# A new order of all stages in an eight-core kernel of two hybrid layers, with 44 idle products in place of 64

**Profiler page.** One profiled execution on the slowest core, in us unless ns is written; L12 is line 12 of the kernel. 1 busy time (PEld: TensorE's weight loads), 2 busy tenths in 40 slices (PEclk: granted clock), 3 DMA queues, 4 the chain that ended last, 5 costly groups with the idle time before them and its releaser, 6 DMA issues.

```text
span 213.3 us, 4020 instructions; the slowest of 8 cores (212.4 to 213.3 us)
## 1 busy us (share of the span) xinstructions
PE 200.6 (94%) x1539; PEld 137.4 (64%) x1539; DVE 114.3 (54%) x212; ACT 112.0 (53%) x200; POOL 51.2 (24%) x63
## 2 busy tenths in 40 slices
PE   8999999999999999999998999799998799999993
PEld 3767477766776766566564767446856556667993
DVE  1447017548735267140731583461499998995622
ACT  2153663452363825847165417206599998993230
POOL 5820591000000000000000500620017957911400
PEclk9999999999999999999999999999999999999999
DMA  5999633348675000000043000490000001001000
GB/s 100 294 325 309 130 38 42 37 73 175 213 220 176 14 3 0 3 0 3 3 99 98 0 3 0 109 270 22 0 0 0 5 0 49 0 2 51 0 3 25
DMA packets 20931, 15.42 MB, mean 72 GB/s; under 512 B 14344, under 2 KB 17288, under 8 KB 20912
## 3 DMA queue, kind: packets, MB, share of 16 engines
q1 hardware_dynamic: 20912, 15.16, 27.5%
HBM read 13.98 MB, written 0.92 MB: 70 GB/s over the span
## 4 chain that ended last, share of the span: by engine, by line
PE 83%; DVE 5%; ACT 5%; issue 3%; POOL 2%; POOLq 0%; ACTq 0%; DVEq 0%
PE strips L835 11%; PE strips L801 11%; PE attn_out L849 6%; PE ps L1001 5%; PE ps L1057 5%; PE ps L822 5%; PE attn_out L630 3%; PE strips L639 3%; ACT probs L1155 3%; PE ps L736 3%; PE ps L1071 3%; PE ps L747 2%; PE ps L639 2%; PE attn_out L1071 2%; PE ps L873 2%
## 5 line engine op out<-in xcount | busy, mean ns | idle before, releaser
L1155 ACT ACTIVATE probs<-strips 128x1024 f32<-128x1024 f32 x32 | 31.9, 1022 | 15.7 <-PE strips L835 15.3
L1376 DVE TENSOR_REDUCE row_max_B<-strips 128x4 f32<-128x1024 f32 x24 | 28.8, 1222 | 20.1 <-PE strips L801 19.8
L835 PE MATMUL strips<-q_heads_b,k_heads_b 32*128 32x256 f32 x192 | 23.5, 399 | 0.1
L1685 POOL TENSOR_TENSOR rstd_wo<-veps_wo,half_neg 128x2 f32<-128x2 f32 x1 | 0.7, 725 | 87.1 <-DVE veps_wo L1346 87.1
L801 PE MATMUL strips<-k_heads_b,q_heads_b 32*128 32x256 f32 x192 | 20.2, 399 | 1.0 <-DVE row_max_B L1376 0.7
L835 PEld LDWEIGHTS strips<-q_heads_b,k_heads_b 32*128 32x128 f32 x192 | 15.5, 184 | 3.8 <-issue 0.6
L1729 POOL TENSOR_TENSOR hb<-nt,e_k 128x1024 f32<-128x1024 f32 x5 | 11.7, 2355 | 19.4 <-DVE e_k L1505 15.6
L801 PEld LDWEIGHTS strips<-k_heads_b,q_heads_b 32*128 32x128 f32 x192 | 12.9, 184 | 5.2 <-issue 2.2
L1376 DVE TENSOR_REDUCE row_max_A<-strips 128x4 f32<-128x1024 f32 x8 | 9.8, 1226 | 10.0 <-PE strips L801 9.5
L1239 ACT ACTIVATE strips<-wmq,side_pack 128x255 f32<-128x255 f32 x32 | 13.2, 476 | 0.0
L849 PE MATMUL attn_out<-probs,vb 128*32 128x256 f32 x192 | 12.6, 385 | 0.6 <-ACT probs L1155 0.4
(11 more groups left out here) (335 smaller groups left out, 410.6 us busy)
## 6 DMA issues: line engine op xcount, KB each, us to landing
pos<-t_scr SPq DMA_DIRECT2D x16, 192.0 KB
w_e<-in_w_e SPq DMA_DIRECT2D x8, 256.0 KB, 7.3
probs<-in_w_e SPq DMA_DIRECT2D x8, 256.0 KB, 4.8
pack_room<-in_b_pack SPq DMA_DIRECT2D x2, 640.0 KB, 10.3
hb<-in_b_pack SPq DMA_DIRECT2D x2, 640.0 KB, 13.1
work<-in_b_pack SPq DMA_DIRECT2D x1, 640.0 KB, 8.3
side_pack<-in_side SPq DMA_DIRECT2D x1, 528.0 KB
t_scr<-table_row SPq DMA_DIRECT2D x16, 32.0 KB, 3.3
```

Of the source, the lines that this page charges most:

```text
L835: mm = pe.matmul(o[:, (2 * h + kc) * L:(2 * h + kc + 1) * L], head_of(k_heads, kind, u, h, kc * P, P), head_of(q_heads, kind, u, h, 0, L), ...
L1155: act.activation(heads.rearrange("p h a b -> p (h a b)"), strip_half(b, "score", kind, u), ACT.Exp).then_inc(s_exp, 1)
L1376: dve.tensor_reduce(out=top.rearrange("p q h -> p h q"), in_=strip_half(b, "max", kind, u).rearrange("p (h q t) -> p h q t", h=UNIT, q=HAL ...
```

**Starting point.**

- time, median of 3 runs: 217.07 us (216.72 to 217.1)
- span of the profiled execution: 213.3 us (212.4 to 213.3 over the cores)
- TensorE busy, share of the span: 200.6 us, 94%
- VectorE busy: 114.3 us, 54%
- ScalarE busy: 112.0 us, 53%
- GpSimd busy: 51.2 us, 24%
- share of the chain that ended last: PE 83%, DVE 5%, ACT 5%, issue 3%
- granted TensorE clock: 1.00 on all cores
- read from HBM: 13.98 MB

**Computes.**

```python
xn = _layernorm(x)
# A: one encoder block, 16 heads of 8, with a bias by relative position
# B: six attention nodes in a row, 8 heads of 16
x = x + _L0_attn_ref(xn, ...) + _L0_ffn_ref(xn, ...)
xn = _layernorm(x)
# a Mamba block (a scan over 256 steps, 16 states, 256 channels) with its feed-forward part
# 8 experts, of which each token takes the best 2, all computed densely
x = x + _L1_attn_ref(xn, ...) + _L1_ffn_ref(xn, ...)
return x

# the node loop of B: node c needs node c-1
for c in range(6):
    n = min(c + 1, 5); s = c - n
    q = ew[c, 0] * (nodes[c - 1] @ We[eq] + be[eq])
    k = ew[c, 1] * (nodes[s] @ We[ek] + be[ek])
    v = ew[c, 2] * (nodes[s + n // 2] @ We[ev] + be[ev])
    nodes[c] = act_w[c] * _mha(q, k, v, Wq[c], Wk[c], Wv[c], Wo[c]) + q
```

**Modification.** The list is written anew: the same 412 entries, in another order on all engines, with 44 idle products asked for in place of 64. The string that hands out PSUM banks follows the new order. No function changes. The first lines, and those from node 5's end to the scans (lines that the text doesn't speak of are left out):

```diff
 SCHEDULE = """
-warm prep_t prep_stats prep_apply a_stack.0 fold_k.0 a_write fold_q.0 fold_v.0 k.0 q.0 aproj max.B.0 top.B.0 top.B.1 w_down.0 top.B.2 max.B.1 v.0
-fold_k.1 top.B.3 prep_root max.B.2 rows.B.1 max.B.3 exp.B.0 pads score.B.0 fold_k.2 fold_q.1 rows.B.3 exp.B.1 score.B.1 late.0 score.B.2+1 score.B.3
-values.B.0.0 scaled.0 exp.B.2 exp.B.3 values.B.0.1 out.B.0 table post_b.0 fold_q.2 ctx.0+2 node.0 k.1 add.0 q.1 fold_q.3 max.B.4 a_stack.1 top.B.4
-v_read t_rows.0 max.B.5 top.B.5 t_rows.1 k.2 fold_q.4 max.B.6 rows.B.5 top.B.6 fold_v.1 exp.B.4 max.B.7 score.B.4 top.B.7 fold_v.2 fold_k.3 rows.B.7+1
...
-score.B.23 exp.B.23 values.B.5.0 values.B.5.1 att ff_apply post_b.5+2 out.B.5 end_y ctx.5 node.5 end_apply z_t+27 o_read expert.0+3 end_x expert.1+3
-end_root inproj xc late.2 bcdt+2 n0_stats n1_apply dtend conv bc soft n0_root expert.2+1 dtx expert.3+2 state.0 state.1+2 decay.0 state.2+1 expert.4
-spread_c.0+2 decay.1 expert.5 expert.6 expert.7+1 scan.0 w_up.3 w_down.3 w_up.4 mix.0 state.3+1 spread_c.1+1 w_up.5 decay.2 decay.3 scan.1 mix.1
...
+warm prep_root prep_stats fold_k.0 prep_apply w_down.0 fold_q.0 fold_q.1 prep_t fold_q.2 k.0 top.B.0 top.B.1 a_stack.0 q.0 table max.B.0 top.B.2
+max.B.1 aproj top.B.3 max.B.2 max.B.3 rows.B.1 fold_v.0 fold_k.1 score.B.0 exp.B.0 score.B.1 rows.B.3 exp.B.1 v.0 score.B.2 pads score.B.3
+values.B.0.0 values.B.0.1 fold_k.2 exp.B.2 post_b.0 exp.B.3 out.B.0 fold_k.3 ctx.0+1 node.0 k.1 q.1 fold_v.1 scaled.0 top.B.4 top.B.5 arrange.0
...
+exp.B.21 exp.B.22 score.B.22 v.5 score.B.23 exp.B.23 values.B.5.0 values.B.5.1 post_b.5 out.B.5 ctx.5+5 end_y end_apply end_x node.5+1 end_root
+n0_stats dt_fold.1 z_t+23 n1_apply conv bc inproj expert.0 xc expert.1 soft dtx w_down.3 bcdt dtend n0_root expert.2+2 expert.3 state.0 w_down.4
+state.1+2 state.2+1 decay.0 expert.4 expert.5 state.3 decay.1 scan.0 router spread_c.0 mix.0 expert.6 expert.7 scan.1 decay.2 mix.1 expert.8+2
...
 """.split()
 
 BANKS = (
-    "0120120101010120120121212120120120202012012012121210210212121021021010101203714560237102710271271027102712172172172172"
-    "71207120712"
+    "102101201010021021021011010221021002201220102121212012122002101201201012021356471026701270210271072170127127172172127170"
+    "107207210"
 )
```

More of the change, by code:

```diff
@@ L88 @@
[L88 to L99, removed]
@@ L100 @@
-score.B.23 exp.B.23 values.B.5.0 values.B.5.1 att ff_apply post_b.5+2 out.B.5 end_y ctx.5 node.5 end_apply z_t+27 o_read expert.0+3 end_x expert.1+3
-end_root inproj xc late.2 bcdt+2 n0_stats n1_apply dtend conv bc soft n0_root expert.2+1 dtx expert.3+2 state.0 state.1+2 decay.0 state.2+1 expert.4
-spread_c.0+2 decay.1 expert.5 expert.6 expert.7+1 scan.0 w_up.3 w_down.3 w_up.4 mix.0 state.3+1 spread_c.1+1 w_up.5 decay.2 decay.3 scan.1 mix.1
-expert.8 router expert.9+2 w_up.6 scan.2 silu.1 expert.10 spread_c.2 mix.2 skip add.1 rank silu.2 sum.0 state.4 w_up.7 decay.4 spread_c.3+1 sum.1
@@ new lines @@
+max.B.1 aproj top.B.3 max.B.2 max.B.3 rows.B.1 fold_v.0 fold_k.1 score.B.0 exp.B.0 score.B.1 rows.B.3 exp.B.1 v.0 score.B.2 pads score.B.3
+values.B.0.0 values.B.0.1 fold_k.2 exp.B.2 post_b.0 exp.B.3 out.B.0 fold_k.3 ctx.0+1 node.0 k.1 q.1 fold_v.1 scaled.0 top.B.4 top.B.5 arrange.0
+scaled.1 max.B.4 max.B.5 fold_q.3 v.1 max.B.6 max.B.7 rows.B.5 k.2 score.B.4 late.0 top.B.6 score.B.5 exp.B.4 top.B.7 rows.B.7+1 exp.B.5 exp.B.6
+fold_v.2 fold_q.4 score.B.6 score.B.7 scaled.2 top.A.0 values.B.1.0 exp.B.7 max.A.0 top.A.1 max.A.1 out.B.1 values.B.1.1 fold_k.4 post_b.1 max.A.2
@@ new lines @@
+max.A.3 ctx.1 top.A.2 top.A.3 node.1 fold_k.5 rows.A.0 q.2 rows.A.1 max.B.8 t_rows.0 max.B.9 k.3 values_a w_down.1 top.B.8 top.B.9 top.B.10 max.B.10
+rows.B.9 exp.B.8 max.B.11 score.B.8 top.B.11 v.2 rows.B.11 exp.B.9 score.B.9 exp.B.10 exp.B.11 score.B.10 exp.A.0 out.B.2 k.4 score.B.11 score.A.0
+exp.A.1 values.B.2.0 values.B.2.1 fold_v.3 post_b.2 score.A.1 top.A.4 max.A.4 ctx.2 fold_v.4 node.2 exp.A.2 score.A.2 max.A.5 w_up.0 q.3 exp.A.3
+bias_end t_rows.1 top.A.5 fold_q.5 max.B.12 add.0 max.B.13 top.B.12 values.A.0.0 score.A.3 a_write top.B.13 max.B.14 rows.B.13 top.B.14 w12 out.A.0
@@ new lines @@
+v.3 top.B.15 max.B.15 exp.B.12 score.B.12 out.A.1 values.A.1.0 exp.B.13 score.B.13 max.A.6 rows.B.15+2 top.A.6 exp.B.14 exp.A.4 scaled.3 w_down.2
+rows.A.2 max.A.7 exp.B.15 w_up.1 score.B.14 values.B.3.0 score.A.4 top.A.7 xn_bo score.B.15 exp.A.5 t_rows.2 a_stack.1 rows.A.3 out.B.3 post_a.0
+score.A.5 t_rows.3 values.B.3.1 fold_v.5 pos.0 post_b.3 top.B.16 score.A.6 top.B.17 score.A.7 arrange.1 ctx.3 node.3 values.A.2.0 exp.A.6 exp.A.7
+late.1 q.4 post_a.1 max.B.16 out.A.2 max.B.17 values.A.3.0 out.A.3 top.B.18 max.B.18 max.B.19 rows.B.17 v_read top.B.19 post_a.2 post_a.3 exp.B.16
@@ new lines @@
+score.B.16 pos.1 score.B.17 rows.B.19 late.2 exp.B.17 v.4 gather exp.B.18 scaled.4 score.B.18 score.B.19 w_up.2 values.B.4.0 pos.2 values.B.4.1
+exp.B.19 bias_ff post_b.4 wo_y out.B.4 pos.3 wo_apply wo_root ctx.4+1 node.4 consts top.B.20 k.5 o_write q.5 top.B.21 ab_t max.B.20 top.B.22 dt_fold.0
+max.B.21 top.B.23 ff_root ff_y scaled.5 o_read max.B.22 w_up.3 w_up.4 rows.B.21 exp.B.20 ff_apply max.B.23 score.B.20 rows.B.23 score.B.21 att
+exp.B.21 exp.B.22 score.B.22 v.5 score.B.23 exp.B.23 values.B.5.0 values.B.5.1 post_b.5 out.B.5 ctx.5+5 end_y end_apply end_x node.5+1 end_root
@@ new lines @@
+n0_stats dt_fold.1 z_t+23 n1_apply conv bc inproj expert.0 xc expert.1 soft dtx w_down.3 bcdt dtend n0_root expert.2+2 expert.3 state.0 w_down.4
+state.1+2 state.2+1 decay.0 expert.4 expert.5 state.3 decay.1 scan.0 router spread_c.0 mix.0 expert.6 expert.7 scan.1 decay.2 mix.1 expert.8+2
+spread_c.1 spread_c.2 scan.2 mix.2 decay.3 scan.3 expert.9+2 expert.10+1 mix.3 scan.4 skip mix.4 decay.4 scan.5 w_up.5 add.1 mix.5 state.4 w_down.5
+sum.0 scan.6 state.5 spread_c.3 add.2 sum.1 add.3 expert.11 mix.6 scan.7 expert.12 add.4 mix.7 state.6 spread_c.4 add.5 sum.2 w_up.6 w_up.7 decay.5
@@ L108 @@
+expert.13 rank w_down.6 spread_c.5 sum.3 decay.6 state.7 n0_apply sum.4 expert.14 expert.15 decay.7 spread_c.6 silu.1 sum.5 silu.2 y expert_y.0
+spread_c.7 sum.6 silu.3 expert_y.1 n2_root sum.7 expert_y.2 x2 n2_stats w_down.7 n2_apply expert_y.3 silu.4 silu.5 expert_y.4 silu.6 h_t add.6 silu.7
+expert_y.5 ffn.0 expert_y.6 ffn.1 expert_y.7 ffn_out total add.7 store
 """.split()
 BANKS = (
-    "0120120101010120120121212120120120202012012012121210210212121021021010101203714560237102710271271027102712172172172172"
```

**Effect.** Change in run time: +2.7%.

| | before | after |
|---|---|---|
| time, median | 216.89 us (4 runs, 215.17 to 217.1) | 221.85 us (4 runs, 221.37 to 222.01) |
| ratio, 95% interval | | 1.027 (1.0224 to 1.0316) |
| span of the profiled execution | 213.3 us | 220.1 us (217.6 to 220.1 over the cores) |
| granted TensorE clock, mean of a core | 0.999 to 1.000 | 0.958 to 0.977 |
| TensorE busy | 200.6 us, 94% | 201.7 us, 92% |

The changed kernel is slower. The span grew by 6.8 us and the median by 5.0 us, because the profiled execution of before had no core with a lowered clock, while in others of its executions a core stood at 0.984 and took 215 to 216 us.

The account below looks back on a forecast made before the run. The prediction took TensorE, busy for 94% of the span, to bound the kernel. It summed 217.1 + 7.5 + 1 - 2 - 3.5 = 220.1 us and predicted 220.0 us, with a range of 213.5 to 226.0.

Parts of the forecast that it names:

- The first `max` was to start 8.3 us late: Start of TensorE's queue: first `max`, at 12.41 us before, can't start before about 20.7 us; load landings stay.
- a net 7.5 us: Net loss at the start: the late first `max` set against `fold_q.1`, `fold_q.2` and `table` done in the wait.
- 1 us was set for a slow TensorE and a late rearranging of A's queries and keys together: Added loss, 1 us together: ScalarE's `table` waiting for loads, later rearranging of A's inputs, TensorE slow after standing idle.
- The wait for the table was to set the start: Start of TensorE: one-hot table lands at 19.65 us, `table` runs 1.0 us, and only then can the first `max` start.
- `inproj` ahead of the experts was to give 2 us: After `z_t`: `inproj` goes before the two experts with six idle products, worth about 2 us down to the scans.
- Fewer idle products and tighter nodes were to give 3.5 us: Some 20 fewer idle products (4.3 us, only where TensorE has other work) and tighter waits in nodes: 3.5 us for both.
- The other side: Rival: the wait for `table` is given back in nodes and scans, giving 213.5 us; chance 0.22 of faster by over 0.2%.

**Why the prediction was right on the side and short on the sizes.**

**The main cause.** The new order puts `fold_q.1`, `fold_q.2` and `table` ahead of the first `max` on TensorE, and they wait for loads that land at 11.5, 13.8 and 20.4 us. TensorE works through its list in order, so it idles, and with the first wait its clock falls to half, on the slowest core until past 25 us. The first `max` started at 22.30 us in place of 12.41 us, and node 0 ended 11.2 us late. With most of the first stages and SyncE's copies put back in the old order, and the nodes, scans and end left in the new one, the kernel took 214.72 us against 216.82 us for the kernel before, a ratio of 0.9924, where the changed kernel has 1.027. The start and the late copies together thus cost 3.5% of 216.9 us, about 7.5 us, and all the rest of the new order is a gain of some 1.6 us. Behind so late a start the copies cost nothing by themselves: with the second stacking of A's inputs alone moved up, the changed kernel took 221.71 us in place of 221.85 us. They count once the start is mended: with `fold_q.1`, `fold_q.2` and `table` alone put back it took 219.08 us, and TensorE then stood waiting at 51 us for the stacked keys.

**The first `max` was to start 8.3 us late, with the loads landing as before.** Right but for the clock. The landing of pack 1 moved by 0.1 us and that of the table by 0.8 us, the first `max` by 9.9 us on the slowest core. With the waits filled by idle products, so that the clock stays at 1.00, the first `max` came 8.7 us and node 0's end 7.9 us later than before; the prediction had a net 7.5 us for this.

**1 us was set for a slow TensorE and a late rearranging of A's queries and keys together.** This is the term that was mis-sized most. The clock alone is worth 3.3 us at node 0's end on the slowest core, and 2.4 us of the time: 219.41 us with the waits filled, 221.85 us without. From 10 to 25 us TensorE was granted 0.50 to 0.53 there and ran the four products of `q.0` in 1.91 us in place of 1.03. The prediction named the slow TensorE but didn't work out how much work would stand behind the waits at half the clock. The Trainium skill, in TensorE: Matmul & The Clock Gate, Part 1: The HAM clock gate, says that the array's default state is the throttled one, at half the full clock, and that activity releases it. The trace agrees in kind: the granted clock of the starved stretch is 0.50, and it rises between 25 and 30 us, behind a stretch with TensorE busy for 4.52 us of 5. But work doesn't always bring it back so soon: with `table` alone moved early in the kernel before, one core stayed at 0.50 through 20 us in which TensorE counted as busy throughout.

**The wait for the table was to set the start.** Half right. With the table's load issued first, so that `table` waited for nothing, the time fell by only 1.2 us, to 220.63 us. The wait for pack 1, 2.82 us in the changed kernel and 3.26 us in this one, came with half the clock, and at that clock the work ahead of the first `max` lasts nearly until the table's old landing. That the 66 KB of the table landed 13.9 us after the issue, but 6.0 us after it when it was issued ahead of the packs' 3.2 MB, agrees with the Trainium skill, DMA: Bandwidth & Descriptors, Queues, rings and completion order: each DMA engine takes descriptors in the order of its ring.

**`inproj` ahead of the experts was to give 2 us.** Its place gave 2.84 us at `inproj` itself and 1.5 us at the first state. The rest went to ScalarE, where a second expert's Silu and a 1.28 us load of a function table now stand directly ahead of the softplus; the load used to fall into a wait. This is read from the two traces and was not tried by itself, so it isn't shown as a cause.

**Fewer idle products and tighter nodes were to give 3.5 us.** The nodes gave 1.6 us (11.2 us late at node 0's end, 9.65 at `z_t`) and the scans and the end 1.3 us, 2.9 us in all. How much of that is due to fewer products and how much to the order was not separated.

**The sum.** In spans: +11.2 - 1.6 - 1.5 - 1.3 = +6.8 us, where the prediction had +3.0. The median time rose by less, 5.0 us, since the kernel before loses some clock in part of its executions as well; 221.85 us lies inside the range of 213.5 to 226. The side and the place were right. The size was short by 2.0 us in time and 3.8 us in spans, most of it the clock, and the two gains that were set too high add to it.

**The other side was that the wait is given back in the nodes and scans.** It wasn't: nodes 1 to 3 ran in 20.5, 20.5 and 24.9 us after the change and in 20.6, 20.6 and 25.5 us before. TensorE has nearly no idle time there into which 11 us could vanish: in each stretch of 5 us from 30 to 100 us it counted as busy for 4.26 us or more in the kernel before.

**What to carry to other kernels.**

Before an entry is moved up in the list of an engine that works in order, look up when the load that it waits for lands, and not only whether the engine has time: one such entry, `table` alone, took the kernel before from 215.34 to 233.74 us. Price a wait on TensorE as its length and then, on the core that fares worst, the work behind it at half the clock; if the wait can't go, 34 idle products in the three waits got back 2.4 us here. And when one wait is removed and the gain doesn't show, look for the next one before the theory is dropped: here the loads hid the stacked keys, these hid the values, and only with all of them moved did the better order show, and not all of it, as a wait of 1.30 us for a row maximum still cost some cores their clock.

**What the runs showed of the hardware that was not expected.**

- A core's clock fell with a wait of 2.82 us on TensorE at the start. In the middle of node 2, in one execution, waits of 1.75 to 2.47 us for the same copy took the clock down on six cores, and waits of 1.11 and 1.35 us left it at 1.00 on the other two. But the length of the last wait doesn't settle it: in another kernel all eight cores waited 1.30 us for a row maximum near 14 us, and two of them were granted 0.66 and 0.71 from 15 to 20 us while six kept 1.00. With the start undone and the second stacking moved up, three cores were granted 0.66 from 10 to 15 us where, on the slowest of them, TensorE had waited 0.47 and 0.63 us; core 5 had the same two waits and kept 1.00.
- How long the lower clock lasts differs between the cores of one execution: with `table` alone moved early, core 1 was granted 0.88 from 25 to 30 us and 1.00 from there on, core 5 stayed at 0.50 to 40 us, with a wait ahead of it that was the shorter of the two, 7.62 us against 8.16. Their spans are 223.9 and 230.8 us. With eight cores the slowest decides, so such a wait costs what its unluckiest core pays.
- At the lower clock a busy share says little: on that core 5 TensorE counted as busy for 5.00 us of 5.00 with 26 products in the stretch from 35 to 40 us.
